# The inverse transform along H by even and odd frequencies on TensorE's quadrants, with the joining sums on VectorE and GpSimd

**Profile.** The page is one execution under the profiler, slowest core; times in us unless marked ns, Lnnn a source line. Parts: engine busy times, 40 slices in busy tenths (PEclk is TensorE's granted clock), DMA queues, the critical chain, the costliest instruction groups (busy, mean ns, idle before and its releaser), DMA issues.

```text
span 5349.0 us, 123803 instructions
## 1 busy us (share of the span) xinstructions
PE 5190.8 (97%) x45328; PEld 2959.8 (55%) x45328; DVE 3236.0 (60%) x5517; ACT 1894.8 (35%) x3586; POOL 2768.8 (52%) x2166
## 2 busy tenths in 40 slices
PE   6999999999999999999999999999999999999999
PEld 4464564745647456474564745647456474554745
DVE  5575655656556565565655656566565655656556
ACT  2242332424324243242432424324243342433424
POOL 3826628265381753817438174381744717347183
PEclk9999999999999999999999999999999999999999
DMA  4022140221402214032140321403123130231403
GB/s 108 14 70 52 26 103 13 70 52 26 105 10 70 52 26 105 13 74 46 32 99 13 76 43 35 96 14 88 30 48 83 22 94 16 61 70 26 101 5 72
DMA packets 599836, 288.95 MB, mean 54 GB/s; under 512 B 567920, under 2 KB 572528, under 8 KB 599280
## 3 DMA queue, kind: packets, MB, share of 16 engines
q1 hardware_dynamic: 599280, 281.17, 22.9%
HBM read 128.53 MB, written 100.66 MB: 43 GB/s over the span
## 4 chain that ended last, share of the span: by engine, by line
PE 96%; DVE 2%; issue 1%; ACT 1%; DMA 0%; POOL 0%; SPq 0%; DVEq 0%; ACTq 0%; POOLq 0%
PE bank L518 58%; PE bank L494 6%; PE bank L703 6%; PE bank L509 4%; PE bank L632 4%; PE bank L638 4%; PE bank L717 3%; PE bank L715 3%; PE bank L692 3%; PE bank L511 2%; DVE S L803 1%; DVE S L801 1%; ACT O L759 0%; DMA T<-x 0%; DVE S L307 0%
## 5 line engine op out<-in xcount | busy, mean ns | idle before, releaser
L518 PE MATMUL bank<-S,M 64*64 64x512 f32 (+1 forms) x15552 | 1830.7, 555 | 59.3 <-DVE S L803 26.7
L518 PE MATMUL bank<-O,M 64*64 64x512 f32 (+1 forms) x15552 | 1827.1, 556 | 1.6
L801 DVE SCALAR_TENSOR_TENSOR S<-bank,prm,S 128x512 f32<-128x512 f32 x1152 | 858.1, 745 | 1356.3 <-PE bank L518 1356.3
L759 ACT ACTIVATE O<-bank,prm 128x512 f32<-128x512 f32 (+1 forms) x1296 | 803.3, 650 | 2307.8 <-PE bank L518 2270.3
L518 PEld LDWEIGHTS bank<-S,M 64*64 64x64 f32 x15552 | 735.9, 133 | 1029.2 <-issue 1005.3
L518 PEld LDWEIGHTS bank<-O,M 64*64 64x64 f32 x15552 | 740.0, 133 | 828.2 <-issue 809.4
L445 POOL TENSOR_SCALAR S<-S,prm 128x1024 f32<-128x1024 f32 (+1 forms) x432 | 1131.8, 2620 | 0.1
L803 DVE SCALAR_TENSOR_TENSOR S<-bank,prm,S 128x512 f32<-128x512 f32 x1152 | 864.9, 751 | 40.5
L441 POOL TENSOR_TENSOR mark<-const 1x1 f32<-1x1 f32 x432 | 79.9, 185 | 1266.0 <-PE bank L518 1266.0
L448 POOL TENSOR_SCALAR S<-S,prm 128x512 f32<-128x512 f32 x384 | 596.6, 1554 | 0.0
L415 POOL TENSOR_TENSOR w_in<-w_in,const 128x768 f32<-128x768 f32 x16 | 23.5, 1467 | 1084.7 <-DMA par_in<-par 1084.7
(11 more groups left out here) (64 smaller groups left out, 4661.9 us busy)
## 6 DMA issues: line engine op xcount, KB each, us to landing
T<-x SPq DMA_DIRECT2D x68, 768.0 KB, 8.3
T<-x SPq DMA_DIRECT2D x34, 1536.0 KB, 14.2
ring_own<-S SPq DMA_DIRECT2D x384, 128.0 KB, 2.4
out<-ring_own SPq DMA_DIRECT2D x256, 192.0 KB, 3.4
out<-O SPq DMA_DIRECT2D x240, 192.0 KB, 3.0
w_in<-w SPq DMA_DIRECT2D x48, 384.0 KB, 3.0
out<-O SPq DMA_DIRECT2D x16, 144.0 KB, 2.2
hw_in<-hw SPq DMA_DIRECT2D x16, 96.0 KB, 2.4
```

Source lines behind the costliest of these rows:

```text
L518: return mm(o[c * NB:(c + 1) * NB, 0:n], m[r * NB:(r + 1) * NB, col:col + NB], v[r * NB:(r + 1) * NB], start=start, stop=stop)
L759: act.activation(O1[s % 2][0:rows, t, 0:n], mix_bank(t)[0:rows, 0:n], ACT.Relu, bias=bias).then_inc(o1_ready, 1)
L801: dve.scalar_tensor_tensor(v, y, q[0:rows, hi:hi + 1], v, ALU.max, ALU.add).then_inc(upper_added, 1)
```

**Old kernel.**

| what | value |
|---|---|
| time, median of three runs | 5351.1 us |
| the profiled execution's own time | 5351.2 us |
| its span in the profile | 5349.0 us |
| TensorE matmul busy | 5190.8 us, 97% of the span |
| TensorE weight load busy | 2959.8 us, 55% |
| VectorE busy | 3236.0 us, 60% |
| ScalarE busy | 1894.8 us, 35% |
| GpSimd busy | 2768.8 us, 52% |
| mean granted clock of TensorE | 0.999 of full speed |
| chain that ended last: TensorE's share | 96% |
| chain: products of the network, L518 | 58% |
| chain: inverse along H, L703 | 6% |

**Computes.**

```python
xh = jnp.fft.rfft2(xf32, axes=(1, 2))                 # blocks: (..., nb, bs)
o1r = relu(ein(xr, w1[0]) - ein(xi, w1[1]) + b1[0])
o1i = relu(ein(xi, w1[0]) + ein(xr, w1[1]) + b1[1])
o2r = ein(o1r, w2[0]) - ein(o1i, w2[1]) + b2[0]
o2i = ein(o1i, w2[0]) + ein(o1r, w2[1]) + b2[1]
y = softshrink(o2r, 0.01) + 1j * softshrink(o2i, 0.01)
out = jnp.fft.irfft2(y, s=(H, W), axes=(1, 2)) + x
# layer 3: Xh = f.real - f.imag; o2 = relu(Xh @ w1 + b1) @ w2 + b2
#          out = ifft2(softshrink(o2, 0.01)).real + x
```

**Modification.** The H frequencies are stored in the order 0, 2, ..., 126, 1, 3, ..., 127, by a reordering of the columns of `dft_h`. The inverse along H is split: for each channel, two 64-row halves of the output partitions, each with one 64 x 64 product for the even and one for the odd frequencies, in separate banks. A buffer is now two banks with eight channels; there are 12 per unit, in a rotation of four that uses all eight banks. ScalarE copies two single rows to `V` and the odd part to SBUF (`odd_h`); VectorE forms the cosine rows as sums and differences of the even part, read from PSUM, and the odd part. The sine rows are joined on VectorE for seven buffers, and on GpSimd for buffers 1, 3, 5, 7 and 9, for which ScalarE also copies the even sines to SBUF (`even_s`). In `add_edges` the mirrored sum is one instruction per half.

```diff
@@ -28,7 +28,7 @@
 HM_1, HM_2 = slice(0, CB), slice(CB, 2 * CB)
 PAR_COLS, HPAR_COLS = 9, 5
 
-CONST_SHAPES = [("dft_w", P), ("dft_h", P), ("idft_h", P), ("idft_w_sum", P), ("idft_w_diff", P), ("identity", P),
+CONST_SHAPES = [("dft_w", P), ("dft_h", P), ("idft_h", HALF), ("idft_w_sum", P), ("idft_w_diff", P), ("identity", P),
                 ("edge_a", CB), ("edge_lower", CB), ("edge_upper", CB), ("sign", W_COLS), ("hartley_gain", 2 * CB),
                 ("par_mul0", PAR_COLS), ("par_add0", PAR_COLS), ("par_mul", PAR_COLS), ("par_add", PAR_COLS),
                 ("hpar_mul", HPAR_COLS), ("hpar_add", HPAR_COLS), ("gain0", 2), ("mirror", 2)]
@@ -49,7 +49,11 @@
 N_STEP = (NLAYER + 1) * N_G
 N_TILE = 3 * N_COMPLEX + 2 * N_G
 N_B = 3 * N_G
-N_C = CB // 4
+
+C_CH = 8
+N_C = CB // C_CH
+POOL_C = [j for j in range(1, N_C - 1, 2)]
+HF = np.array(list(range(0, H, 2)) + list(range(1, H, 2)))
 POS = np.array([0, HALF] + list(range(1, HALF)))
 RING = 8
 MLP_BANKS = 5
@@ -160,8 +164,11 @@
     c_h = cos(np.outer(k65, n))
     c_h[[0, 64]] *= 0.5
     s_h = sin(np.outer(k63, n))
-    m["dft_h"] = np.vstack([c_h, s_h])
-    m["idft_h"] = np.hstack([cos(np.outer(n, k65)), sin(np.outer(n, k63))])
+
+    m["dft_h"] = np.vstack([c_h, s_h])[:, HF]
+    even, odds = HF[:HALF], HF[HALF:]
+    m["idft_h"] = np.vstack([np.hstack([cos(np.outer(even, n[0:33])), sin(np.outer(even, n[1:32]))]),
+                             np.hstack([cos(np.outer(odds, n[0:32])), sin(np.outer(odds, n[1:33]))])])
 
     edge = cos(np.outer(POS[:2], n))
     c_w, s_w = 2 * cos(np.outer(k63, n)), 2 * sin(np.outer(k63, n))
@@ -223,6 +230,10 @@
 
         O1t = sb("O1", [P, 2 * 3 * 4 * P])
         O1 = [O1t[:, i * 12 * P:(i + 1) * 12 * P].rearrange("p (t n) -> p t n", n=4 * P) for i in range(2)]
+
+        odd_h = [O1t[:, i * C_CH * HALF:(i + 1) * C_CH * HALF].rearrange("p (h c) -> p h c", c=C_CH) for i in range(4)]
+        even_s = [O1t[:, (4 * HALF + 31 * i) * C_CH:(4 * HALF + 31 * (i + 1)) * C_CH].rearrange("p (h c) -> p h c", c=C_CH)
+                  for i in range(2)]
         ring_own = sb("ring_own", [P, 4 * 8 * CB])
         rows_out = [t[:, 8 * i * CB:8 * (i + 1) * CB].rearrange("p (h c) -> p h c", c=CB)
                     for t in (O1t, ring_own) for i in range(4)]
@@ -261,7 +272,8 @@
         upper_added = sem("upper_added")
         edge_step, edge_done = sem("edge_step"), sem("edge_done")
         t_done, t_taken = sem("t_done"), [sem("t_taken_act"), sem("t_taken_dve")]
-        c_done, c_taken = sem("c_done"), [sem("c_taken_act"), sem("c_taken_dve")]
+        c_done, c_kept = sem("c_done"), sem("c_kept")
+        c_joined, c_sines_joined = sem("c_joined"), sem("c_sines_joined")
         d_done, odd_ready, rows_ready = sem("d_done"), sem("odd_ready"), sem("rows_ready")
         stored = [sem(f"stored{r}") for r in range(RING)]
 
@@ -281,7 +293,8 @@
             return bank[:, 6 if q == T_EDGE else T_BANKS[t_place(q) % len(T_BANKS)], :]
 
         def c_bank(j):
-            return bank[:, (6, 7, 3, 4)[j % 4], :]
+
+            return [bank[:, b, :].rearrange("p (c h) -> p h c", h=HALF) for b in ((6, 7), (3, 4), (5, 0), (1, 2))[j % 4]]
 
         def d_banks(k):
             return [bank[:, 2 * (k % 3) + t, :] for t in range(2)]
@@ -302,10 +315,6 @@
             o = (lower(g), upper(g), part_b(g))[i]
             n = o.shape[1] * P
             copy(o.rearrange("p k s -> p (k s)"), b_bank(j)[:, 0:n]).then_inc(b_taken[e], 1)
-
-        def take_c(copy, j, e):
-            copy(V[:, :, 4 * j:4 * j + 4],
-                 c_bank(j).rearrange("p (c h) -> p h c", h=P)).then_inc(c_taken[e], 1)
 
         def take_turn(copy, q, e):
             g, t = T_TILES[q]
@@ -326,6 +335,11 @@
                     copy(ZT[:, P - CB:CB, im:im + n], part[:, :, 0, :])
                     last = copy(ZT[:, P - CB:CB, im + n:im + 2 * n - 1], part[:, :, 1, 0:n - 1])
             last.then_inc(t_taken[e], 1)
+
+        def join_sines(eng, v, even, odds):
+            q = HALF // 2
+            eng.tensor_tensor(v[:, HALF + 1:HALF + q, :], even, odds[:, q:HALF - 1, :], ALU.add)
+            return eng.tensor_tensor(v[:, HALF + q + 1:, :][:, ::-1, :], odds[:, q:HALF - 1, :], even, ALU.subtract)
 
         def fold(eng, k, u, shared=False):
             if shared or k == LOAD_OF.index(LOAD_OF[k]):
@@ -478,6 +492,9 @@
                     for i in range(AHEAD, N_G):
                         take_difference(u, i)
                     pool.wait_ge(mlp_taken, u * N_TILE + N_TILE)
+                    for i, j in enumerate(POOL_C):
+                        pool.wait_ge(c_kept, u * N_C + (j + 1))
+                        join_sines(pool, V[:, :, C_CH * j:C_CH * (j + 1)], even_s[i % 2], odd_h[j % 4]).then_inc(c_sines_joined, 1)
 
         @block.tensor
         def _(pe):
@@ -693,18 +710,24 @@
                     last.then_inc(t_done, 1)
                 for j in range(N_C):
 
-                    needed = {0: T_EDGE, 1: T_EDGE + 2, 2: T_EDGE + 3, 3: T_EDGE + 4, (P - CB) // 4: N_TT - 1}.get(j)
+                    needed = {0: T_EDGE + 2, 1: T_EDGE + 4, 2: T_EDGE + 6, 3: N_TT - 1}.get(j)
                     if needed is not None:
                         for e in range(2):
                             pe.wait_ge(t_taken[e], u * t_copies(N_TT - 1, e) + t_copies(needed, e))
-                    if j >= 4:
-                        pe.wait_ge(c_taken[j % 2], u * (N_C // 2) + ((j - 4) // 2 + 1))
-                    for i in range(4):
-                        last = mm(c_bank(j)[:, i * P:(i + 1) * P], ZT[:, 4 * j + i, :], mat["idft_h"],
-                                  start=True, stop=True)
+                    else:
+                        pe.wait_ge(c_joined, u * N_C + (j - 3))
+                        if j - 4 in POOL_C:
+                            pe.wait_ge(c_sines_joined, u * len(POOL_C) + (POOL_C.index(j - 4) + 1))
+                    pe.nop(nofuse=True)
+                    for i in range(C_CH):
+                        for half in range(2):
+                            rows = slice(half * HALF, (half + 1) * HALF)
+                            for r in range(2):
+                                last = mm(c_bank(j)[r][rows, :, i], ZT[r * HALF:(r + 1) * HALF, C_CH * j + i, rows],
+                                          mat["idft_h"][r * HALF:(r + 1) * HALF], start=True, stop=True)
                     last.then_inc(c_done, 1)
-                for e in range(2):
-                    pe.wait_ge(c_taken[e], (u + 1) * (N_C // 2))
+                pe.wait_ge(c_joined, (u + 1) * N_C)
+                pe.wait_ge(c_sines_joined, (u + 1) * len(POOL_C))
                 for k in range(NCHUNK):
                     if k >= 3:
                         pe.wait_ge(rows_ready, u * NCHUNK + (k - 2 + DRAINED))
@@ -781,9 +804,14 @@
                         if t_engine(q) == 0:
                             act.wait_ge(t_done, u * N_TT + (q + 1))
                             take_turn(copy, q, 0)
-                    for j in range(0, N_C, 2):
+                    for j in range(N_C):
                         act.wait_ge(c_done, u * N_C + (j + 1))
-                        take_c(copy, j, 0)
+                        (even, odds), v, q = c_bank(j), V[:, :, C_CH * j:C_CH * (j + 1)], HALF // 2
+                        copy(v[:, q, :], even[:, q, :])
+                        copy(v[:, HALF + q, :], odds[:, HALF - 1, :])
+                        if j in POOL_C:
+                            copy(even_s[POOL_C.index(j) % 2], even[:, q + 1:, :])
+                        copy(odd_h[j % 4], odds).then_inc(c_kept, 1)
                     for k in range(NCHUNK - 1):
                         act.wait_ge(d_done, u * NCHUNK + (k + 1))
                         if k >= 2:
@@ -825,8 +853,9 @@
                 for v, e, col in sums:
                     f = factor if len(parts) == 2 else mat["mirror"][:, col:col + 1]
                     dve.scalar_tensor_tensor(v[:, :, 0:1], e[:, :, 0:1], f, v[:, :, 0:1], ALU.mult, ALU.add)
-                    last = dve.scalar_tensor_tensor(v[:, :, 1:P], e[:, :, 1:P][:, :, ::-1], f, v[:, :, 1:P],
-                                                    ALU.mult, ALU.add)
+                    for cols in (slice(1, HALF), slice(HALF, P)):
+                        last = dve.scalar_tensor_tensor(v[:, :, cols], e[:, :, cols][:, :, ::-1], f, v[:, :, cols],
+                                                        ALU.mult, ALU.add)
                 last.then_inc(edge_done, 1)
 
             def layers(u):
@@ -881,9 +910,16 @@
                         if t_engine(q) == 1:
                             dve.wait_ge(t_done, u * N_TT + (q + 1))
                             take_turn(dve.tensor_copy, q, 1)
-                    for j in range(1, N_C, 2):
-                        dve.wait_ge(c_done, u * N_C + (j + 1))
-                        take_c(dve.tensor_copy, j, 1)
+                    for j in range(N_C):
+                        dve.wait_ge(c_kept, u * N_C + (j + 1))
```

(8 more changed lines are left out.)

**Forecast.** TensorE bounded the old inverse along H, 22.3 us per unit; VectorE's 15.6 us of sums plus 2.2 and 0.1 us would make about 18. Saving 4.2 us, 67 us over 16 units, gave 5284 us, 5245 to 5350 for 8 in 10.

**Effect.** The edit cost 0.92% of the run time.

The changed kernel takes 5399.9 us (median of four runs, 5398.5 to 5403.8) against 5351.1 us: 0.92% slower, ratio 1.0092 with a 95% interval of 1.0075 to 1.0110. The profiled execution took 5400.9 us, its span is 5399.0 us.

What follows compares the result with a forecast made beforehand.

Steps and rivals of the forecast that it cites:

- The step that failed: Inverse along H: 29 ns loads meant the array set the pace, so up to about 20 ns per record (15 us) hides.
- Half the array time: Inverse along H: 768 quadrant records need half the array time, 10.7 us per unit, if four quadrants run together.
- VectorE 38 sums at 0.41 us, 15.6 us; ScalarE 13.4 us: Joining in the inverse along H, per unit: VectorE's sums take 15.6 us, ScalarE's copies 13.4 us, just ahead.
- no longer the limit: Inverse along H: TensorE would wait for joined buffers and stop setting the stage's time, about 18 us.
- 2.2 us ahead of the first sum, 0.1 us behind the last: Ends of the inverse along H: first product block and its copy about 2.2 us, after the last sum 0.1 us.
- 4.2: Inverse along H: us saved per unit, from 22.3 to about 18, making 67 us over 16 units.
- The other edge operations: VectorE's extra edge operations would stay off the path, adding no time.
- The strongest way to the other side: Inverse along H: 768 loads at 29 ns take 22.3 us, 2.5 us more per unit, 5391 us; slower overall had 0.19.

**Why the prediction was wrong.**

The forecast was 5284 us, 67 us faster; the kernel became 49 us slower. The main cause is that TensorE runs out of instructions in the new inverse along H: the 384 short products of a unit are 768 records, each a load and a product, and need six 16 KB packets of instructions; a packet came every 3.9 us and was used up in 2.1 us. So the stage took 24.08 us where 18 were forecast, 97 us more over 16 units, and 22.48 stood before. The second half of the loss is a lower TensorE clock at the start of the following stage, the inverse along W: 22.21 us in place of 20.64.

- *The step that failed: quadrant loads at 29 ns ahead of longer products show that the array set the pace and not the issue, so up to 20 ns a record would hide.* The row had a burst of 16 loads; the new stage, too, runs 154 to 271 records before its first stop. A burst says what the array takes, not how long instructions keep coming at that pace. Both are measured now: 17 ns a record while instructions last, 24.08 / 768 = 31 ns over the stage. The first stop of each unit comes after the same number of records in both turns of the loop over the units, at places in the program that have no wait. With each product cut in two, twelve packets made the stage 46.8 us, again 3.9 us each (44.1 us in the unit with the highest clock). With a quarter of the records taken away, and more array time in their place, it fell to 20.57 us and the kernel to 5350.7 us, with every copy, join and wait as it was.
- *Half the array time, 10.7 us if four quadrants run together.* Nearly: 64 records took 1.09 us when a long product ahead of them gave the instructions time to arrive, 13.1 us for the twelve buffers.
- *VectorE 38 sums at 0.41 us, 15.6 us; ScalarE 13.4 us.* Right: the sums took 0.40 to 0.42 us, and the ScalarE copies 609, 384 and 175 ns, 13.4 us added up. But TensorE was to be "no longer the limit", and VectorE waited 12.6 us in a unit for ScalarE, which waited for TensorE. Without the sine sums, a third of VectorE's work, the stage still took 22.4 us.
- *2.2 us ahead of the first sum, 0.1 us behind the last.* Right: 2.0 and 0.13 us. With 15.6 us between them the forecast's own terms make 17.9 us, 4.4 us less than its 22.3; it went on with 4.2, which is 3 us over the kernel.
- *The other edge operations stay off the path.* Right: everything outside the two stages went from 288.11 to 288.06 us a unit.
- *The strongest way to the other side, loads no faster than 29 ns, 5391 us.* Close in time by luck, wrong in mechanism: the loads ran at 17 ns and then stopped.
- *Missing from the sum: the clock.* Ahead of the inverse along W, TensorE now waits 2.3 to 2.7 us for the last buffer's copy and joins, where it waited 0.9 us; then, in 13 of 16 units, the granted clock is at the lower level for some microseconds, 1.57 us a unit on average, 25 us in all. With one long product in that wait, 11 of 16 units were at 20.66 us and the kernel gained 12.5 us; without the sine sums the wait was 1.6 us, and 12 units were at that time. Long products in the gaps within the stage instead left 21.96 us. So the wait carries most of this part; what lowered the clock in the other five units is open.

The Trainium skill's page "Runtime: NRT & Kernel Launch" (Instruction fetch mechanics) says that an engine's instruction memory is a FIFO refilled in 16 KiB blocks of 256 instructions, and that fetching is hidden because issuing is slower. The trace agrees on the block, 768 loads and 768 products in six packets; it does not agree that fetching is hidden: 115 us of "issue" in front of these products. Why a packet takes 4 us to come, where the profile shows the queue otherwise idle, no run here settles.

**What to carry to other kernels.**

Cutting products into smaller ones raises the number of instructions as it lowers the array time: count both, and set instructions against a supply that is measured over a long stretch, not in a burst. Unnamed "issue" time that begins in the middle of a buffer, with packets on the instruction queue at the same rhythm, is the mark of it. And a wait of TensorE of 2.3 us between two stages may be paid a second time, in the clock of the next.

**What the runs showed of the hardware.**

- TensorE's instructions came at one 16 KB packet per 3.8 to 3.9 us (mean from start to start) when it used them as fast as it could, that is one record (a load and a product) per 30 ns. At 56 ns a record the stops were gone.
- Four 64 x 64 quadrants ran side by side: with instructions in time, loads started in groups of four, one group every 58 ns, against 112 ns for one record of 128 columns on the whole array. Two 64 x 128 halves started in pairs, one pair every 112 ns, though each product streamed 64 columns. So the time of a group goes with the columns that are loaded (64 or 128). Products of half the columns on the quadrants, 32 in place of 64, ran no faster within a burst, 15 to 16 ns a record in both. The Trainium skill's "TensorEngine Tiling (Array Packing)" (Tiling Modes, Key Properties) says that different tiles can load and multiply in parallel: the groups of four and the pairs agree.
- A full-array product between quadrant products took 1.06 us where the first of a stage took 0.86 us: 0.2 us more. That the change of form and back costs this is likely, but was not tried by itself.
